# Attention on one core: values and projections one pair later, queries and values through DRAM, inverse sums earlier

### Which function is being tuned?

```python
q = (x @ Wq).reshape(B, L, H, DH)          # H = 16, KV = 4, DH = 64
k = (x @ Wk).reshape(B, L, KV, DH)
v = (x @ Wv).reshape(B, L, KV, DH)
q = q * cos + _rotate_half(q) * sin
k = k * cos + _rotate_half(k) * sin
attn = softmax(einsum('bqkgd,bskd->bkgqs', qg, k) * DH ** -0.5)
out = einsum('bkgqs,bskd->bqkgd', attn, v).reshape(B, L, H * DH)
return out @ Wo
...
h = h + attention(layernorm(h))            # L = 768 tokens, B = 8
h = h + ffn(layernorm(h))                  # y = sum over the two chosen experts
```

### Which lines change?

- The last two tiles of an iteration are transposed at step 1 of the next one, and the eight groups of values start at step 3 instead of 1. The output copies and the projections move two steps on; the last of them fall into step 1 of the next iteration.
- Queries go by one store to a DRAM buffer and four loads, in place of 16 moves inside SBUF. Values of a batch go to DRAM in 4 stores, and each group is loaded back in 4 loads, in place of 16 moves. The copy of new values waits for those stores and no longer for the moves.
- The inverse sums are formed at step 7 instead of 17, and sent ahead of the query loads.
- In later batches than the first, the three refinements of the layernorm's inverse root run on GpSimd. The value projections of batch 0 move from the start into the first iteration.
- The last block loads both accumulators to SBUF, adds on VectorE and stores, in place of a copy and an accumulating DMA.

```diff
-    FIRST = N_JOBS + K_JOBS + Q_JOBS + V_JOBS + Q_JOBS
-    FIRST_AT = {"n": 0, "k": 3, "q": 7, "v": 11, "q1": 14}
-    PER_BATCH = sum(len(u) for u in JOBS)
-    JOB_AT = {0: [], 4: [17, 21, 23, 23], 7: [17, 19, 19, 21, 21, 23, 23], 8: [17, 17, 19, 19, 21, 21, 23, 23]}
+    FIRST = N_JOBS + K_JOBS + Q_JOBS + Q_JOBS
+    FIRST_AT = {"n": 0, "k": 3, "q": 7, "q1": 11}
+    JOB_AT = {0: [], 4: [19, 21, 23, 25], 7: [19, 19, 21, 21, 23, 23, 25], 8: [19, 19, 21, 21, 23, 23, 25, 25]}
 
     GROUP = 3
-    GROUP_AT = {2 * n + 1: n for n in range(NJ // GROUP)}
-    TURN_AT = {s: [s - 3, s - 2] for s in range(3, STEPS, 2)}
-    TURN_AT[STEPS - 1] += [STEPS - 2, STEPS - 1]
-    O_AT = {16: (0, 1), 17: (2, 3)}
-    INV_AT = 17
-    STATS_AT = [(KV - 2, 17), (KV - 2, 19), (KV - 2, 21), (KV - 1, 17), (KV - 1, 19), (KV - 1, 21)]
-    STATS_1_AT = [(0, 17), (0, 17), (0, 19), (0, 19), (0, 21), (0, 21)]
+    GROUP_AT = {2 * n + 3: n for n in range(NJ // GROUP)}
+    O_AT = {18: (0, 1), 19: (2, 3)}
+    INV_AT = 7
+    STATS_AT = [(KV - 2, 19), (KV - 2, 21), (KV - 2, 23)]
+    STATS_1_AT = [(0, 17), (0, 19), (0, 21)]
     LINKS = 6
     NORMS = 2 * TT + 15
-    Q_MOVES, K_MOVES, V_MOVES = 4 * GH, 4, NQ * NQ
+    Q_MOVES, K_MOVES, V_MOVES, V_STORES = 4, 4, NQ, NQ
...
+        q_d = nc.dram_tensor("q_d", (P, 2, SEQ), F32, kind="Internal").ap()
+        v_d = nc.dram_tensor("v_d", (2, KV, QD, NQ, TT, DH), F32, kind="Internal").ap()
...
         def jobs(b, g):
 
+            if (b, g) == (0, 0):
+                return V_JOBS + Q_JOBS
             if last_batch(b):
-                return Q_JOBS if g < KV - 2 else []
+                return (Q_JOBS, Q_JOBS, [], [])[g]
             return JOBS[g]
 
         def job_no(b, g, n):
 
-            before = min(g, KV - 2) * len(Q_JOBS) if last_batch(b) else sum(len(u) for u in JOBS[:g])
-            return b * PER_BATCH + (len(FIRST) + before + n)
+            return len(FIRST) + sum(len(jobs(*divmod(i, KV))) for i in range(b * KV + g)) + n
 
         def jobs_before(b, g, n):
 
-            if g > 0:
-                return job_no(b, g - 1, n)
-            return job_no(b - 1, KV - 1, n) if b else FIRST_AT["q1"] + n
+            if (b, g) == (0, 0):
+                return FIRST_AT["q1"] + n
+            if (b, g) == (0, 1):
+                return job_no(0, 0, len(V_JOBS) + n)
+            return job_no(*divmod(b * KV + g - 1, KV), n)
+
+        def v_made(b):
+
+            return job_no(b - 1, KV - 1, len(JOBS[KV - 1])) if b else job_no(0, 0, len(V_JOBS))
 
         def jobs_at(b, g, s):
-            rows = jobs(b, g)
-            return [(n, rows[n]) for n in range(len(rows)) if JOB_AT[len(rows)][n] == s]
+            found = []
+            for late in (STEPS, 0):
+                bb, gg = divmod(b * KV + g - (late > 0), KV)
+                if bb >= 0:
+                    rows = jobs(bb, gg)
+                    found += [(bb, gg, n, rows[n]) for n in range(len(rows)) if JOB_AT[len(rows)][n] == s + late]
+            return found
...
+        def stats(eng, n, at):
+
+            k = Tally(eng, norm_dve, n * NORMS)
+            k.n = (0, TT // 2, TT, 2 * TT + 3, 2 * TT + 7, 2 * TT + 11)[at]
...
+            elif at == 2:
+                eng.wait_ge(norm_dve, k.base + k.n)
+                for t in range(TT):
+                    k.mark(eng.bn_aggr(mv[:, t, :], st[:, t, :]))
+                eng.wait_ge(norm_dve, k.base + k.n)
+                link(eng.tensor_scalar(ve[:], mv[:, :, 1], EPS, None, ALU.add))
+                link(eng.tensor_scalar(y[:].bitcast(I32), ve[:].bitcast(I32), 1, None, ALU.arith_shift_right))
+                link(eng.tensor_scalar(y[:].bitcast(I32), y[:].bitcast(I32), -1.0, float(0x5f3759df), ALU.mult, ALU.add))
+            elif at == 3:
+
+                eng.wait_ge(norm_dve, k.base + k.n)
+                refine()
...
-                def move_q(par, i):
-                    hold(sp, part["q"], i * (2 * LINKS) + 2 * LINKS)
+                def store_q(b, g):
+                    i = b * KV + g
+                    hold(sp, part["q"], (i + 1) * (2 * LINKS) + 2 * LINKS)
+                    hold(sp, q_in[g % 2], (b * 2 + (g // 2 + 1)) * (Q_MOVES * 16))
+                    sp.dma_start(q_d, qp[:]).then_inc(q_stored, 16)
+
+                def load_q(par, i):
+                    hold(sp, q_stored, i * 16 + 16)
                     for r in range(2):
                         for h in range(2):
                             at = DH * r + HH * h
-                            for j in range(GH):
-                                sp.dma_start(qT[at:at + HH, par, j, :], qp[HH * j:HH * j + HH, h, :]).then_inc(q_in[par], 16)
+                            sp.dma_start(qT[at:at + HH, par], q_d[:, h, :].rearrange("(j p) s -> p j s", p=HH)).then_inc(q_in[par], 16)
...
+                def store_v(b):
+                    hold(sp, x_out, v_made(b))
+                    pause(sp, v_in, (b - 1) * (KV * V_MOVES * 16))
+                    for n in range(NQ):
+                        sp.dma_start(v_d[b % 2, :, :, n].rearrange("g r t d -> r g t d"), vraw[QD * n:QD * n + QD]).then_inc(v_stored, 16)
 
                 def move_v(b, g):
                     pause(sp, pv_done, (b * KV + g) * NJ)
-                    hold(sp, x_out, FIRST_AT["q1"] if b == 0 else job_no(b, 0, 0))
+                    hold(sp, v_stored, b * (V_STORES * 16) + V_STORES * 16)
                     for q in range(NQ):
-                        for n in range(NQ):
-                            sp.dma_start(vrep[QD * q:QD * q + QD, n], vraw[QD * n:QD * n + QD, g]).then_inc(v_in, 16)
+                        sp.dma_start(vrep[QD * q:QD * q + QD], v_d[b % 2, g]).then_inc(v_in, 16)
...
+                    if g == 0 and b > 0:
+                        store_v(b)
                     if not last_it(i):
-                        move_q((g + 1) % 2, i + 1)
-                        if g == KV - 1:
-                            hold(sp, part["k"], b * (2 * LINKS) + 4 * LINKS)
-                            move_k(0, 0)
+                        store_q(b, g)
+                    if not first_it(i):
+                        move_inv(i - 1)
+                    if not last_it(i):
+                        load_q((g + 1) % 2, i + 1)
+                    if g == KV - 1 and not last_it(i):
+                        hold(sp, part["k"], b * (2 * LINKS) + 4 * LINKS)
+                        move_k(0, 0)
+                    if first_it(i):
+                        store_v(b)
                     move_v(b, g)
                     if not first_it(i):
-                        move_inv(i - 1)
                         store(i - 1)
...
-                        if (job, c) == ("v", 0):
-                            free = v_in, i * (V_MOVES * 16) + V_MOVES * 16
-                        evacuate(O[:, n % NQ], job_no(b, g, n), job, c, h, free)
+                            free = part["k"], bb * (2 * LINKS) + (c + 1) * LINKS
+                        if (job, c) == ("v", 0) and i:
+                            free = v_stored, bb * (V_STORES * 16) + V_STORES * 16
...
+                    if n > 0:
+                        for at in range(3, 6):
+                            stats(pool, n, at)
...
+                    if not last_batch(b) and g == 1:
+                        normalise(b + 1)
                     if not last_it(i):
                         for c in range(2):
-                            rotate(pool, "q", c, i * 2 + (2 + c), scratch, jobs_before(b, g, 2 * c + 2), (q_in[g % 2], (b * 2 + (g // 2 + 1)) * (Q_MOVES * 16)))
+                            rotate(pool, "q", c, i * 2 + (2 + c), scratch, jobs_before(b, g, 2 * c + 2), (q_stored, i * 16 + 16))
                     if g == KV - 1 and not last_batch(b):
                         for c in range(2):
                             rotate(pool, "k", c, b * 2 + (2 + c), scratch, job_no(b, 2, len(Q_JOBS) + 2 * c + 2), (k_in[1], (b * 2 + 2) * (K_MOVES * 16)))
-                    if not last_batch(b) and g == (0 if b else 1):
-                        normalise(b + 1)
...
-                        for n in TURN_AT.get(s, ()):
-                            turn(i, par, n)
+                        if s % 2 and s > 1:
+                            for n in (s - 3, s - 2):
+                                turn(i, par, n)
+                        elif s % 2 and not first_it(i):
+                            for n in (STEPS - 2, STEPS - 1):
+                                turn(i - 1, 1 - par, n)
                         if s == INV_AT and not first_it(i):
                             invert(i - 1, 1 - par)
...
+        even, odd = sb("f_even", [P, NB, TT * D]), sb("f_odd", [P, NB, TT * D])
+        even_in, odd_in = ([sem(f"f_{n}_in{b}") for b in range(NB)] for n in ("even", "odd"))
+        summed, f_stored = sem("f_summed"), sem("f_stored")
+
+        def rows(d, b):
+            return d[SEQ * b:SEQ * b + SEQ, :].rearrange("(p t) d -> p (t d)", p=P)
+
         with nc.Block() as block:
```

(84 more changed lines are left out.)

### What does the profiler show before the change?

How to read it: one execution, slowest core, us unless ns; L and a number is a source line. 1 busy time by engine, 2 the same in 40 slices (tenths; PEclk the granted TensorE clock), 3 DMA queues, 4 the chain that set the end, 5 groups by cost and what they waited for, 6 DMA issues and landing times. The chain is left out here.

```text
span 2485.2 us, 59391 instructions
## 1 busy us (share of the span) xinstructions
PE 2104.7 (85%) x21124; PEld 1268.0 (51%) x21125; DVE 1781.9 (72%) x3303; ACT 1074.4 (43%) x2468; POOL 892.3 (36%) x781
## 2 busy tenths in 40 slices
PE   0447999999999999998999998984998739999990
PEld 0432444444444444444444444432877639999980
DVE  8429999999999999998999998992344424444440
ACT  2014555555555565555555565551111114444430
POOL 1043244344344444443443442411133334444441
PEclk6567999999999999999999999987999769999995
DMA  4122333333333333333333333325666258898878
GB/s 148 36 70 53 91 86 97 98 88 94 97 91 90 104 92 88 102 94 87 101 93 90 84 91 89 92 70 179 222 229 224 88 149 210 211 214 212 211 170 205
DMA packets 207992, 306.99 MB, mean 124 GB/s; under 512 B 59552, under 2 KB 151200, under 8 KB 207648
## 3 DMA queue, kind: packets, MB, share of 16 engines
q1 hardware_dynamic: 173216, 252.26, 36.2%
q0 software_dynamic: 21888, 39.20, 8.1%
q10 hardware_dynamic: 12672, 12.58, 1.5%
HBM read 154.07 MB, written 80.64 MB: 94 GB/s over the span
## 5 line engine op out<-in xcount | busy, mean ns | idle before, releaser
L629 ACT ACTIVATE a_prob<-ps_s,a_nmax 128x768 f32<-128x768 f32 x768 | 686.3, 898 | 626.7 <-DVE a_nmax L748 626.7
L748 DVE TENSOR_REDUCE a_nmax<-ps_s 128x1 f32<-128x768 f32 x768 | 698.3, 948 | 102.0 <-PE ps_s L561 91.3
L754 DVE STREAM_TRANSPOSE a_probT<-a_prob 128x768 f32<-128x768 f32 x768 | 698.9, 951 | 16.8 <-ACT a_prob L629 16.8
L561 PE MATMUL ps_s<-a_kT,a_qT 64*128 64x384 f32 x3072 | 638.1, 531 | 85.3 <-ACT a_prob L629 72.9
L568 PE MATMUL ps_o<-a_probT,a_vrep 32*64 32x384 f32 x12288 | 565.2, 494 | 29.3 <-DVE a_probT L754 29.1
L561 PEld LDWEIGHTS ps_s<-a_kT,a_qT 64*128 64x128 f32 x3072 | 266.5, 192 | 434.3 <-ACT a_prob L629 294.5
L690 POOL TENSOR_TENSOR a_o<-a_o,a_invrow 128x1536 f32<-128x1536 f32 x32 | 110.5, 3452 | 880.0 <-DMA a_invrow<-inv_d 864.6
L568 PEld LDWEIGHTS ps_o<-a_probT,a_vrep 32*64 32x64 f32 x12288 | 245.5, 132 | 322.2 <-issue 133.3
L448 POOL TENSOR_TENSOR a_prod<-a_raw,a_table 128x384 f32<-128x384 f32 x312 | 303.5, 1007 | 59.4 <-ACT a_raw L621 55.8
L1284 POOL DMA_INDIRECT acc_d<-e_y,e_row_i x104 | 161.5, 1552 | 250.2 <-DVE e_y L1304 246.8
L915 PE MATMUL ps_ra<-wo,r_oT 128*128 128x256 f32 x768 | 192.1, 407 | 40.3 <-DMA r_oT<-oT_d 24.4
(11 more groups left out here) (203 smaller groups left out, 1335.4 us busy)
## 6 DMA issues: line engine op xcount, KB each, us to landing
e_w<-in_L_ffn_W_dram SPq DMA_DIRECT2D x104, 512.0 KB
a_qT<-a_qp SPq DMA_DIRECT2D x512, 96.0 KB, 2.2
a_vrep<-a_vraw SPq DMA_DIRECT2D x512, 48.0 KB, 1.9
a_invrow<-inv_d SPq DMA_DIRECT2D x64, 384.0 KB, 5.1
oT_d<-a_o SPq DMA_DIRECT2D x32, 768.0 KB, 3.5
r_oT<-oT_d SPq DMA_DIRECT2D x64, 384.0 KB, 6.4
e_x<-xs_d SPq DMA_DIRECT2D x104, 132.0 KB
acc_d<-v_zero POOLq DMA_DIRECT2D x8, 768.0 KB, 10.8
```

The lines of the kernel that those rows point to most:

```text
L561: last = pe.matmul(S[:, s % 2, r, 0:HALF], qT[rows, par, 2 * hp + c, P * t:P * t + P], kT[rows, par, :], start=True, stop=True)
L629: act.activation(prob[:, s % RING, :].rearrange("p (r k) -> p r k", r=2), S[:, s % 2, :, 0:HALF], ACT.Exp, bias=nmax[:, s % RING:s % RING ...
L748: v.tensor_reduce(nmax[:, s % RING:s % RING + 1], S[:, s % 2, :, 0:HALF], AX.XY, ALU.max, negate=True).then_inc(max_ready, 1)
L754: v.transpose(turned(par, s), prob[:, s % RING, :]).then_inc(t_ready, 1)
```

### What were the times without the change?

| | |
|---|---|
| median of 3 runs | 2469.1 us (2466.95 to 2469.69) |
| the profiled execution's own time, and its span | 2486.94 us, 2485.2 us |
| TensorE busy | 2104.7 us (85%) |
| VectorE busy | 1781.9 us (72%) |
| ScalarE busy | 1074.4 us (43%) |
| GpSimd busy | 892.3 us (36%) |
| granted TensorE clock, mean | 0.917 of full speed |

### What was predicted before the run?

VectorE was taken to bound attention, with TensorE almost as full. Idle time -60, small work -15 and start -4 sum to -79 us, less a little for new queueing: about 2392 us, range 2366 to 2425.

### Faster or slower?

Change in run time: -2.5%.

| | before | after |
|---|---|---|
| median | 2468.02 us (4 runs, 2465.5 to 2469.69) | 2406.33 us (4 runs, 2399.32 to 2410.79) |
| span of the profiled execution | 2485.2 us | 2408.7 us |

The ratio is 0.9748 (95% interval 0.9723 to 0.9774): 61.7 us less, where 76 to 77 were forecast. The two profiled executions differ by 76.5 us, more than the medians, because the one of before took 2486.94 us, 19 us over its median.

The account below looks back on a forecast made before the run.

Parts of the forecast that it names:

- the order of steps: Attention, iteration ends: turning the last two tiles at step 1 of the next iteration, values two steps later, should remove VectorE's wait.
- the boundaries: Attention, between iterations: VectorE waits 1.43 us for late scores at each of 31, 44 us in all, to be removed.
- all idle time: Attention: VectorE's waits at iteration ends, its other waits and those tied to ScalarE; 60 of 69 us counted as gain.
- TensorE is almost as full: Attention: said of TensorE beside VectorE, the bound, whose maxima and transposes cost 3.6 us per pair of steps; no size given.
- ScalarE's wait for the replicated values: Attention: 26.3 us in six waits before overwriting values; a DRAM copy ends them a group earlier, some 25 us less.
- The small work: Attention: twelve chained operations per batch, 0.20 us apart, go from VectorE to idle GpSimd; 17 us, of which 15 counted.
- The start: Before the first step: queries arrive through one store and four loads instead of 16 issues, about 4 us less, an estimate.
- The last block: Kernel's end: 18.9 MB of loads and stores at 350 GB/s take 54 us, as long as before; 0 counted, plus or minus 12.

### Why the prediction held, and where its terms missed

The forecast was 2392 us, in a range of 2366 to 2425; the kernel took 2406.33 us against 2468.02, 61.7 us less and not 76.

**The main cause was named rightly: the order of steps.** Before the change four transposes ran together at the end of an iteration, the scores behind them came late, and VectorE stood 1.43 us at the boundary. Turning the last two tiles in the next iteration, with values, output copies and projections two steps later, removes that. With only this order put back, and all the rest of the change kept, the kernel took 2463.02 us, 0.9929 of the kernel before, against 0.9748: 45 us. At full clock an iteration with four query projections alone went from 44.5 to 42.8 us, and VectorE is busy for 42.4 of it.

But the 45 us count too much. About half of the difference between the two traces, 22.8 of 53.5 us, lies in the six iterations with the keys. These took 47.2 us before the change, 47.4 after it and 51.1 with the order put back, so the change as a whole gained nothing there. The other iterations give some 30 us, and a kernel with the new order alone was not run. Put back one at a time, the order costs 45 us and the small work on VectorE 30, which with the last block's 6 is more than the 62 gained: the parts interact.

**The prediction counted 44 us for the boundaries and 60 us of 69 for all idle time. That step was too large, because no term stood for what takes the place of the waits.** The kind of iteration decides. In a batch of the changed kernel they take 42.8 us (query projections alone), 44.1 (three transpose jobs besides), 47.4 (key projections) and 46.0 (value projections). VectorE's idle time fell from 10.5 to 5.6 us per batch, which is 39 us in eight, and its busy time by 1.5 us, which is 12 in eight; 75 were counted for the two. What is left of the idle time sits at the steps with TensorE's jobs: in the iteration with the values VectorE is busy for 20.82 of the first 20.99 us and for 8.02 of the next 11.00. With half of each query and key projection left out, 44.12 fell to 42.81 and 45.99 to 44.52 us, and the kernel to 0.9640, 27 us less. "TensorE is almost as full" stood in the prediction, but no term of its sum came from it.

**ScalarE's wait for the replicated values (26.3 us before) did go, as the prediction said, and its 25 us were nearly right for the traced execution.** Before the change the iterations with the values took 47.3 us with a wait of 0.6 us, 48.8 to 49.7 with 4.4 to 5.3, 54.0 with 6.5 and 56.0 with 10.2. All together are 23 us above seven of 47.3. This is read from the lengths side by side; no run put the wait alone back. It is also a large part of why the traces differ by 67.8 us over attention, more than the medians show: the two longest iterations come with the two longest waits and with a granted clock of 0.94, in an execution 19 us over its median. Whether the other executions had such waits can't be seen, as only one has a trace.

The DRAM copy was not needed for it. With the values moved inside SBUF as before, in the new order, the wait was 0.9 us in all and the kernel took 0.9737 of the kernel before, as the changed one. With the old order of steps and the DRAM copy it was gone as well, so neither the new order nor the DRAM copy is needed for it, and what by itself would be enough was not separated. For the queries' way through DRAM no gain shows either: with it undone the ratio was 0.9728.

**The small work (15 us counted) came out another way.** The prediction priced twelve operations at 0.20 us each, from a stretch in which GpSimd was idle. The change fills the steps where they stood: the inverse sums come early, so GpSimd scales and rotates during the last steps, where it had been idle from 922.13 to 944.00 us. With the operations back on VectorE in steps 19 to 23 one took 2.85 us and four 0.92 us each, the iteration 52.9 to 53.8 us instead of 46.0, and the kernel 2449.64 us (0.9871): 30 us, twice what was counted. With the same operations on VectorE in steps where GpSimd is idle they took 0.12 to 0.17 us, the iteration 48.2 us, and the kernel 2417.7 us (0.9770), some 5 us above the changed one by the ratios, whose intervals overlap. So moving them is worth 30 us against the busy steps and about 5 against quiet ones. The three statistics operations that the change leaves on VectorE pay too, one 0.43 and two 0.92 us, where each took 0.17 or less. So the iteration with the keys gained nothing (47.2 before, 47.4 after), though VectorE's idle time in it fell by 1.5 us. In the two kernels above, where the two of 0.92 us stand elsewhere, it took 46.0.

The Trainium skill bears on this: "SBUF — State Buffer", section "Who interferes with whom", says that VectorE and GpSimd share one pair of ports, which the operation that is issued first holds to its end, and that a VectorE operation with two inputs from SBUF, or one such as `tensor_scalar` in a mode that uses both pairs, contends for it. These traces agree: a `tensor_scalar` on VectorE ended at 922.56 us and GpSimd's operation at 922.54, while maxima (0.91 us) and transposes (0.92 us), with one input each, keep their time beside GpSimd.

**The start (4 us gained) missed by its sign.** The first maximum came 1.7 us later. The store of the queries was issued at 168.93 us, the four loads from 172.27, and the scores began at 182.59; the 16 issues of before began at 168.82 and the scores at 180.90. With the queries moved inside SBUF again, all else kept, the first maximum came at 182.7 us as before. The number of issues was counted and the time of a second trip was not; no row stood behind the 4 us.

**The last block (0 counted) gained 5.9 us,** 53.9 to 48.0 us. The bytes were right, 18.9 MB, and the rate was not: 350 GB/s was taken from the plain copy, and the loads and stores, on the hardware queues only, moved 410 to 437 GB/s for most of the block. Its queues (packets, MB, share of 16 engines, 2355 to 2409 us):

```profile
q1 hardware_dynamic: 2304, 12.58, 57.2%
q10 hardware_dynamic: 1152, 6.29, 28.5%
```

Added up by that batch: -51 in attention, -5.9 and +1.7 make -55. Another -4.5 us in the stages between are the difference of the two traces and were not traced further. The medians say -61.7. Some luck is in the closeness of the forecast: it had the boundaries and the start too high, the last block too low, and the small work at half of what it costs in the new order.

### What carries over to other kernels?

When a stage is bound by one engine with another almost as full, look at each kind of iteration, and at its parts, before counting the first one's idle time as a gain. Here the iteration with the values is held by TensorE in its job steps (less projection work took it from 46.0 to 44.5 us) and by VectorE in the others (1.94 us of VectorE's work there took it to 48.2). A small VectorE operation priced beside an idle GpSimd may cost five times as much or more once the schedule puts GpSimd's work next to it, so look at both timelines of the new order. Compare iterations of one kind with each other: their lengths beside their waits put a price on a wait without a run. And try the order of steps before new copies: from the DRAM copies of queries and values, undone one at a time, no gain shows.

### What was not expected of the hardware?

- VectorE operations on 128x6 elements took 0.12 to 0.17 us beside an idle GpSimd, and 0.92 us (one 2.85 us) while it ran multiplications of 128x384 or 128x1536; the statistics' two estimate operations had means of 0.20 and 0.17 us before, and of 0.73 us each after.
- The granted clock was lower where such stalls stood. In a 52 us stretch with the slow operations it was 0.93; ScalarE waited 7.22 us for VectorE in it, and TensorE up to 5.0 us for ScalarE. In the same iteration of the changed kernel ScalarE's longest wait was 2.0 us and the clock 1.00.
- Eight loads of 768 KB on each of two queues and their stores kept the 16 DMA engines at 0.96 of their time and 393 GB/s over 48 us, where a plain copy followed by accumulating transfers had 0.94 and 233 GB/s.
